# Second layer of an audio tower: a new order of the small pieces beside the heads, and one rounding copy per head

**Profile.** The page is one execution under the profiler, slowest core; times in us unless marked ns, Lnnn a source line. Parts: engine busy times, 40 slices in busy tenths (PEclk is TensorE's granted clock), DMA queues, the critical chain, the costliest instruction groups (busy, mean ns, idle before and its releaser), DMA issues. The chain is left out here.

```text
span 1774.9 us, 25299 instructions
## 1 busy us (share of the span) xinstructions
PE 1381.2 (78%) x8844; PEld 972.1 (55%) x8844; DVE 1051.4 (59%) x2381; ACT 806.7 (45%) x1706; POOL 340.1 (19%) x380
## 2 busy tenths in 40 slices
PE   4689888988988881899993399889789789609920
PEld 3556556656655540788882255556556556408820
DVE  5566675666666543133332267877878878516768
ACT  1255454454545640322220387777777778303300
POOL 0000100000010003355431000303203202225620
PEclk8899999999999985899996579897898897759965
DMA  4000011000001010444310121322322221028867
GB/s 158 1 6 30 19 41 32 22 28 21 31 19 40 29 43 17 142 128 132 123 41 18 35 54 42 103 72 70 102 68 68 78 67 60 26 100 268 266 203 242
DMA packets 140874, 135.07 MB, mean 76 GB/s; under 512 B 58945, under 2 KB 124934, under 8 KB 138569
## 3 DMA queue, kind: packets, MB, share of 16 engines
q1 hardware_dynamic: 125244, 88.46, 17.2%
q0 software_dynamic: 14928, 40.40, 6.8%
q10 hardware_dynamic: 576, 4.58, 0.7%
HBM read 78.89 MB, written 62.96 MB: 80 GB/s over the span
## 5 line engine op out<-in xcount | busy, mean ns | idle before, releaser
L756 DVE TENSOR_REDUCE negm<-ps 128x3 f32<-128x1113 f32 x128 | 168.2, 1314 | 79.5 <-PE ps L487 78.7
L642 ACT ACTIVATE pT<-ps 128x384 f32<-128x384 f32 x306 | 139.7, 491 | 158.1 <-PE ps L506 157.4
L1528 ACT ACTIVATE wide<-wide,negm 124x371 bf16<-124x371 bf16 x384 | 208.1, 632 | 3.4 <-DVE negm L1625 3.4
L1518 ACT CAST wide<-ps 124x372 bf16<-124x372 f32 x384 | 156.6, 492 | 56.7 <-PE ps L1363 55.6
L1625 DVE TENSOR_REDUCE negm<-wide 124x3 f32<-124x1113 bf16 x128 | 166.8, 1303 | 6.6 <-ACT wide L1518 6.5
L504 PE MATMUL ps<-wide 99*128 99x384 bf16 x384 | 131.2, 342 | 24.0 <-ACT pT L642 18.6
L484 PE MATMUL ps<-wide 96*128 96x371 bf16 x384 | 111.1, 338 | 29.3 <-DVE negm L756 28.0
L1376 PEld LDWEIGHTS ps<-cb,wide 124*124 124x124 bf16 (+1 forms) x1152 | 89.2, 154 | 54.0 <-issue 30.3
L1376 PE MATMUL ps<-cb,wide 124*124 124x124 bf16 (+1 forms) x1152 | 111.4, 246 | 8.1 <-DVE qr L1636 4.1
L379 POOL DMA_INDIRECT slots<-xg,slotu x96 | 95.8, 998 | 96.7 <-DVE slotu L1723 69.0
L1634 DVE COPY qr<-ps 124x744 bf16<-124x744 bf16 x128 | 68.8, 537 | 74.8 <-PE ps L1376 74.5
(11 more groups left out here) (303 smaller groups left out, 2881.4 us busy)
## 6 DMA issues: line engine op xcount, KB each, us to landing
wide<-parts SPq DMA_DIRECT2D x23, 640.0 KB, 4.8
wide<-w_expert SPq DMA_DIRECT2D x32, 384.0 KB, 3.9
slots<-cin SPq DMA_DIRECT2D x8, 1060.0 KB, 5.3
big<-slots SPq DMA_DIRECT2D x32, 265.0 KB, 4.4
parts<-zero SPq DMA_DIRECT2D x32, 256.0 KB
raw<-qkv_flat SPq DMA_DIRECT2D x24, 184.5 KB
halves<-xg SPq DMA_DIRECT2D x8, 512.0 KB
parts<-zero SPq DMA_DIRECT2D x32, 115.0 KB
```

The lines of the kernel that those rows point to most:

```text
L642: act.activation(probs0[x % PROBS][:, t, :], ps[:, 3 + c % 2, 0:SP], ACT.Exp, scale=SCALE).then_inc(s_exp, 1)
L756: dve.tensor_reduce(negm[:, :, h], ps[:, 0:3, 0:S], AX, ALU.max, negate=True).then_inc(s_max, 1)
L1518: act.copy(rounded[:, x % 2, j, :], ps[0:HP, SCORED[j], 0:HQ]).then_inc(s_rnd, 1)
L1528: act.activation(probs[:, x % 2, j, 0:S], rounded[:, x % 2, j, 0:S], ACT.Exp, bias=negm[0:HP, j, x % H:x % H + 1], scale=1.0).then_inc(s_e ...
```

**Starting point.**

| | before |
|---|---|
| median of 3 runs | 1773.35 us (1773.1 to 1776.36) |
| profiled execution, own time | 1776.7 us |
| profiled execution, span | 1774.9 us |
| TensorE matmul busy | 1381.2 us (78%) |
| VectorE busy | 1051.4 us (59%) |
| ScalarE busy | 806.7 us (45%) |
| TensorE busy, 1050 to 1500 us | 401.1 us of 450 |
| rounding copies of the second layer | 1006.5 to 1520.0 us |

**Reference program.**

```python
def _L1_attn_ref(x, conv_w, pe_w, qkv_w, out_w):
    ...
    xs = xs + xs @ pe_w.T
    qkv = (xs @ qkv_w.T).reshape(b, s, 3, d)
    qkv = jnp.transpose(qkv, (0, 2, 1, 3))
    q = qkv[:, 0].reshape(b, h, s, hd).astype(jnp.bfloat16)
    ...
    scores = jnp.einsum('bhqd,bhkd->bhqk', q, k) / scale
    attn = jax.nn.softmax(scores, axis=-1)
    o = jnp.einsum('bhqk,bhkd->bhqd', attn, v)
    o = jnp.transpose(o, (0, 2, 1, 3)).reshape(b, s, d).astype(jnp.float32)
    return o @ out_w.T

def _L1_ffn_ref(hidden_states, gate_w, w_gate_up, w_down, shared_w_gate_up, shared_w_down):
    ...
    logits = x @ gate_w.T
    probs = jax.nn.softmax(logits, axis=-1)
    topk_w, topk_idx = jax.lax.top_k(probs, K)
    ...
```

**Change tried.**

- The last projection to q and k (`qk2`) moves from slot 5 to slot 8, `qk1` from 5 to 6, `qk0` from 4 to 5; `v2` comes in slot 3 ahead of `v` in slot 4.
- The convolution's third tap moves to slot 1 of VectorE, the projection added to it (`pe`) from slot 1 to slot 2, and the rows of the sequence behind (`o`) from slots 2 and 3 to slots 3 and 4.
- The statistics and the normalized rows of the next sequence move from slots 14 and 15 to slots 5 and 9. GpSimd's two short pieces change places.
- The router's marks come behind the copy of the gathered keys; the one-hot part becomes a piece of its own in slot 13, placing goes to slot 14 and the copy of the values to slot 15. The four staging pieces have the slots 13, 14, 15 and 15.
- The three score matmuls go to adjacent banks 0, 1, 2, signal once, and wait once for the rounding of the head before; ScalarE rounds all 124x1116 scores in one copy. The spare banks are 5 and 6.

The diff, cut to its core:

```diff
@@ -1219,10 +1218,10 @@
         HEADS_ALL = NB * H
-        USES = (("tr0", 1), ("tr1", 1), ("pe0", 1), ("pe1", 1), ("o0", -1), ("o1", -1), ("o2", -1), ("v", 1),
-                ("v2", 1), ("qk0", 1), ("qk1", 1), ("qk2", 1), ("t0", -1), ("t1", -1), ("p0", -1), ("p1", -1),
+        USES = (("tr0", 1), ("tr1", 1), ("pe0", 1), ("pe1", 1), ("o0", -1), ("o1", -1), ("v2", 1), ("o2", -1),
+                ("v", 1), ("qk0", 1), ("qk1", 1), ("t0", -1), ("t1", -1), ("p0", -1), ("p1", -1), ("qk2", 1),
                 ("x0", -1), ("x1", -1), ("g", -1), ("sg0", -1), ("sg1", -1), ("d0", -1), ("d1", -1),
-                ("cnt", -1), ("st0", 1), ("st1", 1), ("st2", 1), ("st3", 1))
+                ("st0", 1), ("st1", 1), ("cnt", -1), ("st2", 1), ("st3", 1))
         number = {}
@@ -1249,10 +1248,10 @@
         def spare(n):
-            return ps[:, (2, 6)[n % 2], :]
+            return ps[:, 5 + n % 2, :]
 
         def spare_bf(n, rows, cols):
-            return banks_bf((2, 6)[n % 2], rows, cols)
+            return banks_bf(5 + n % 2, rows, cols)
 
@@ -1357,11 +1356,12 @@
                     r = 32 * (h % QUAD)
+                    if x:
+                        pe.wait_ge(s_rnd, x)
                     for j in range(NJ):
-                        if x:
-                            pe.wait_ge(s_rnd, NJ * (x - 1) + j + 1)
-                        pe.matmul(ps[0:HP, SCORED[j], 0:HQ], qks[b % 2][r:r + 32, g, 0, j * HP:(j + 1) * HP],
-                                  qks[b % 2][r:r + 32, g, 1, :], start=True, stop=True).then_inc(s_u1, 1)
+                        mm = pe.matmul(ps[0:HP, j, 0:HQ], qks[b % 2][r:r + 32, g, 0, j * HP:(j + 1) * HP],
+                                       qks[b % 2][r:r + 32, g, 1, :], start=True, stop=True)
+                    mm.then_inc(s_u1, 1)
 
@@ -1416,7 +1416,7 @@
                             rows_to_columns(xn, q, f"tr{k}", k)
-                    if slot == 1 and here(q):
+                    if slot == 2 and here(q):
                         pe.wait_ge(s_cv, 3 * KC * (q + 1))
@@ -1424,20 +1424,20 @@
                             mm.then_inc(s_made, 1)
-                    if slot == 2 and here(r):
-                        for j in range(2):
-                            back_to_rows(r, j)
                     if slot == 3 and here(r):
-                        back_to_rows(r, 2)
+                        back_to_rows(r, 0)
+                        back_to_rows(r, 1)
                     if slot == 3 and here(q):
                         pe.wait_ge(s_xs, KC * (q + 1))
+                        project(q, "v2", xsT, w_qkv1, (2,), 2 * C, 3 * C)
+                    if slot == 4 and here(r):
+                        back_to_rows(r, 2)
+                    if slot == 4 and here(q):
                         project(q, "v", xsT, w_qkv1, (0, 1), 2 * C, 3 * C)
-                    if slot == 4 and here(q):
-                        project(q, "v2", xsT, w_qkv1, (2,), 2 * C, 3 * C)
+                    if slot == 5 and here(q):
                         project(q, "qk0", xsT, w_qkv1, (0,), 0, 2 * C)
-                    if slot == 5 and here(q):
+                    if slot == 6 and here(q):
                         project(q, "qk1", xsT, w_qkv1, (1,), 0, 2 * C)
-                        project(q, "qk2", xsT, w_qkv1, (2,), 0, 2 * C)
                     if slot == 6 and here(r):
@@ -1451,6 +1451,8 @@
                         project(r, "p1", xnT, w_out1, (2,), 0, C)
+                    if slot == 8 and here(q):
+                        project(q, "qk2", xsT, w_qkv1, (2,), 0, 2 * C)
                     if slot == 9 and here(r):
@@ -1473,7 +1475,11 @@
                             mm.then_inc(s_made, 1)
-                    if slot == 13 and here(r):
+                    if slot == 13 and here(q):
+                        stage(q, 0)
+                    if slot == 14 and here(q):
+                        stage(q, 1)
+                    if slot == 14 and here(r):
                         pe.wait_ge(s_took, r + 1)
@@ -1484,12 +1490,8 @@
                         mm.then_inc(s_made, 1)
-                    if slot == 13 and here(q):
-                        stage(q, 0)
-                    if slot == 14 and here(q):
-                        stage(q, 1)
+                    if slot == 15 and here(q):
                         stage(q, 2)
-                    if slot == 15 and here(q):
                         stage(q, 3)
@@ -1511,17 +1513,16 @@
                         return
-                    for j in range(NJ):
-                        act.wait_ge(s_u1, NJ * x + j + 1)
-                        if x >= 2:
-                            act.wait_ge(s_exp1, NJ * (x - 2) + j + 1)
-                        act.copy(rounded[:, x % 2, j, :], ps[0:HP, SCORED[j], 0:HQ]).then_inc(s_rnd, 1)
+                    act.wait_ge(s_u1, x + 1)
+                    if x >= 2:
+                        act.wait_ge(s_exp1, NJ * (x - 1))
+                    act.copy(rounded[:, x % 2, :, :], ps[0:HP, 0:NJ, 0:HQ]).then_inc(s_rnd, 1)
 
...
                     act.wait_ge(s_max1, x + 1)
-                    act.wait_ge(s_rnd, NJ * (x + 1))
+                    act.wait_ge(s_rnd, x + 1)
                     if x >= 2:
@@ -1540,19 +1541,19 @@
                     if slot == 3 and here(q):
-                        n = made(q, "v")
+                        n = made(q, "v2")
                         if q:
                             act.wait_ge(s_q1w, 48 * q)
+                        act.copy(qkvb[:, 2, 2, :], spare(n)[:, 0:C]).then_inc(s_v1c, 1)
+                    if slot == 4 and here(q):
+                        n = made(q, "v")
                         act.copy(qkvb[:, 0:2, 2, :], spare(n).rearrange("p (t c) -> p t c", t=2)
                                  ).then_inc(s_v1c, 1)
-                    if slot == 4 and here(q):
-                        n = made(q, "v2")
-                        act.copy(qkvb[:, 2, 2, :], spare(n)[:, 0:C]).then_inc(s_v1c, 1)
-                    if slot in (4, 5) and here(q):
-                        for t in ((0,), (1, 2))[slot - 4]:
-                            n = made(q, f"qk{t}")
-                            act.copy(qkvb[:, t, 0:2, :].rearrange("p s c -> p (s c)"), spare(n)
-                                     ).then_inc(s_q1c, 1)
+                    if slot in (5, 6, 8) and here(q):
+                        t = (5, 6, 8).index(slot)
+                        n = made(q, f"qk{t}")
+                        act.copy(qkvb[:, t, 0:2, :].rearrange("p s c -> p (s c)"), spare(n)
+                                 ).then_inc(s_q1c, 1)
                     if slot == 6 and here(r):
@@ -1607,6 +1602,12 @@
                     if here(r):
+                        pool.wait_ge(s_mv3, NT * (r + 1))
+                        pool.tensor_scalar(vare3[:, :], mv3[:, :, 1], LN_EPS, 1.0, ALU.add, ALU.mult
+                                           ).then_inc(s_va3, 1)
+                        pool.wait_ge(s_va3, r + 1)
+                        pool.tensor_tensor(rstd3[:, :], vare3[:, :], half, ALU.pow).then_inc(s_rs3, 1)
+                    if here(r):
                         pool.wait_ge(s_slots, NB * 16)
@@ -1686,6 +1687,9 @@
                     dve.tensor_copy(xg[:, :, C], token[:, :]).then_inc(s_rt, 1)
+
+                def one_hot(r):
+                    at = RT * r
                     for k in range(TOPK):
@@ -1730,7 +1734,8 @@
                         dve.wait_ge(s_cinD, q + 1)
-                        for tap in range(3):
+                    if at in (0, 1) and here(q):
+                        for tap in ((0, 1), (2,))[at]:
                             for k in range(KC):
@@ -1739,17 +1744,20 @@
                                                              ALU.mult, ALU.add).then_inc(s_cv, 1)
-                    if at == 1 and here(q):
+                    if at == 2 and here(q):
                         dve.wait_ge(s_cv, 3 * KC * (q + 1))
...
                                               ).then_inc(s_xs, 1)
-                    if at == 2 and here(r):
+                    if at == 3 and here(r):
                         divide(r, 0)
                         divide(r, 1)
-                    if at == 3 and here(r):
+                    if at == 4 and here(r):
                         divide(r, 2)
+                    if at == 5 and here(m):
+                        dve.wait_ge(s_hin, 32 * (m + 1))
+                        statistics(hin, m, stat, mv, s_st2, s_mv2)
                     if at == 6 and here(r):
@@ -1771,6 +1779,11 @@
                                               ALU.subtract, ALU.mult).then_inc(s_xn3, 1)
+                    if at == 9 and here(m):
+                        dve.wait_ge(s_rs2, m + 1)
+                        for t in range(NT):
+                            dve.tensor_scalar(xn[:, t, :], hin[:, t, :], mv[:, t, 0:1], rstd[:, t:t + 1],
+                                              ALU.subtract, ALU.mult).then_inc(s_xn2, 1)
                     if at == 10 and here(r):
```

(30 more changed lines are left out.)

**Outcome.** Slower: a run takes 2.8% more time than it did.

The changed kernel takes 1825.01 us (median of 4 runs, 1815.5 to 1831.87) against 1774.86 us: a ratio of 1.0276, with a 95% interval from 1.0244 to 1.0309. It is slower by about 50 us. The span of the profiled execution grew from 1774.9 to 1822.6 us, by 47.7 us: 2.2 us before the first exponential of the second layer, 40.3 us between its first and its last, 5.2 us after the last.

The account below looks back on a forecast made before the run. TensorE, busy some 89% of the second layer, was taken to bound it, with ScalarE just behind. Per round 9.6 us lost, 6.3 gained and 0.3 lost made 3.6, over seven rounds 25 us: 1798 us, range 1757 to 1828.

Parts of the forecast that it names:

- the gathering has no slack and slot 12 would wait 9.6 us a round: Second layer, slot 12: with qk2 copied 10 us later, ScalarE waits for gathered rows until 1265.9, losing 9.6 us a round.
- TensorE's wait for the router's marks would give back 3.2 us a round: Second layer: the new deal removes TensorE's waits for the router's marks, 22.5 us over seven rounds.
- the convolution's wait (2 us) and the earlier normalized rows (1 us) would give back 3 us a round: Second layer: TensorE's convolution waits, 13.8 us over seven rounds, vanish; normalized rows ready earlier give another 1 us a round.
- slots with late scores would cost 0.3 us a round: Second layer: heads whose scores now come late add about 0.3 us a round.
- one copy is neutral: Second layer, ScalarE's rounding: one copy takes 1.0 to 1.1 us but starts some 0.4 us later; zero in sum.
- ScalarE sets the pace and all 55.6 us in which it waits for scores come back: Strongest opposite case: 7.9 us a round returns beside 3.2 for marks, outweighing the gathering by 1.5: 1763 us; faster 0.25.
- The sum: Second layer: 9.6 us a round lost against 6.3 gained, plus 0.3; 3.6 us times seven rounds is 25 us slower.

**Why the direction was right and the size too small.**

The prediction was 1798 us, slower by 25 us; the kernel became slower by 50 us (1825.01 against 1774.86 us). A round below is the time for one sequence, in 16 slots of one head each; seven rounds prepare a sequence ahead. **The main cause of the measured outcome is the last q/k projection, which moved from slot 5 to slot 8.** Its result goes out to HBM and is gathered back by six transfers before slot 12 can go on. With the three q/k projections put back in their old slots, and all else of the change kept, the wait for the gathered rows of the later sequences was gone but for 3.0 us in one round, and the kernel took 1791.23 us: 34 of the 50 us. With the last of the three moved alone in the kernel before, the wait appeared (some 10 us a round) and 1776.84 us became 1801.31.

- **That the gathering has no slack and slot 12 would wait 9.6 us a round:** right. The path from the end of the copy to the rows took 22.25 us in one round, where 22.4 had been taken; ScalarE stood for 9.44 us in it and 9.8 us on average over seven rounds, and slot 12 grew by 9.4 us.
- **That TensorE's wait for the router's marks would give back 3.2 us a round:** right in the changed kernel, but not as a gain of its own. Slots 13 to 15 shrank by 3.8 us, from 14.8 to 11.0. Yet with the late projection alone they shrank by 4.4 us, since VectorE made the marks during the stall. And with the marks dealt out alone the kernel took 1776.83 us, ratio 1.0013 (0.9994 to 1.0031). There TensorE idled 1.9 us a round less and was busy 1.9 us a round more for the same matmuls, because its granted clock fell, on average over the round from 0.875 to 0.844.
- **That the convolution's wait (2 us) and the earlier normalized rows (1 us) would give back 3 us a round:** wrong, and the first of the two steps that failed. Slots 0 to 2 shrank by 1.1 us only, and in part because the first two pieces that turn the output rows back, eight matmuls of 1.04 us together, left them for slot 3. Slots 0 to 4 together took 23.5 us before and after, though `qk0` had left them too. TensorE's wait for the convolution went from 13.8 to 0.6 us, but it turned into waits for VectorE's copies of the heads' data, 18.4 us after against 7.4 before. Each slot's VectorE pieces stand ahead of the next head's copies, so a tap taken out of one slot delays the head of the next. With only the convolution dealt out the kernel took 1783.26 us, 0.5% slower than before. For the rows of the next sequence TensorE had waited 3.3 us in the whole layer of the kernel before, 0.5 us a round, and not 1:

```profile
PE ps L1341 <- DVE three L1816: 3.3, 3, 1.3
```

- **That slots with late scores would cost 0.3 us a round:** wrong, the second step. Slots 3 to 8 grew by 2.4 us. TensorE is busy there for 0.8 us more (23.4 against 22.6), since the eight matmuls named above now stand in them, and idle for 1.7 us more (2.0 against 0.3). The spare banks are handed on in one fixed order, and `v2` now stands right behind the two row pieces, whose bank VectorE's division has to empty first: 8.9 us in six rounds, 1.5 us a round, a wait that the kernel before did not have and that stayed at 8.9 us with the q/k projections put back. Another 0.5 us a round (3.1 us in six rounds) is the transposing of the output rows, waiting for the copy of `qk1`. These two waits are read from the traces; no run took them away alone. With the last projection late alone in the kernel before, slots 3 to 8 took 22.3 us, no more than before.
- **That one copy is neutral:** right alone (1778.25 us, ratio 1.0002), but in the new order with the projections back it cost about 13 us by the medians: 1791.23 us with one copy and 1778.0 with three, with intervals that just touch. Runs at the same mean granted clock differ by 1 to 5 us only; the rest goes with the clock, which was at 0.863 or less in five of nine runs with one copy and in two of ten with three. Of the changed kernel's own four runs, one at 0.866 took 1815.5 us and three at 0.853 to 0.854 took 1824.4 to 1831.87.
- **That, on the other side, ScalarE sets the pace and all 55.6 us in which it waits for scores come back:** this was the case for a faster kernel, and it did not happen; the wait grew to 61.1 us.
- **The sum:** by slots the forecast was 9.6 - 6.3 + 0.3 = 3.6 us a round (its parts of 2.0, 3.2 and 1 add up to 6.2, not 6.3), and measured were 9.4 (slot 12) - 3.8 (13 to 15) - 1.1 (0 to 2) + 2.4 (3 to 8) - 0.7 (9 to 11) = 6.2 us. The large term, slot 12, was right; what gives time back, less the new waits, came to 3.2 us instead of 6.0. The runs split the same 6.2 us another way. All of the change without the late projections made the round 0.3 us longer (67.2 against 66.9), where the forecast had it 6.0 shorter. Adding the late projections made it 5.9 us longer (73.1), not 9.6, since slots 13 to 15 became 2.0 us and slots 3 to 11 1.5 us shorter with it. So two errors of the forecast offset each other in part, and that it came as near as half of the measured change was in part luck. The seven rounds with a sequence ahead made 41.9 us, the last gave back 1.6, together the 40.3 us between the first and the last exponential; the 7.4 us before and after them were in no term.

The 17.4 us in which the six gathering transfers are issued are long for what they move. In the kernel before, the writing transfers, with rows of 512 bytes, had been issued in at most 5.39 us for some 556 KB (two of 192 and one of 172.5 KB); the gathering ones move about as much in pieces of 96 bytes. The Trainium skill, page "DMA: Bandwidth & Descriptors", section "Why small descriptors are slow (HBM only)", names a fixed cost per packet and per descriptor. The two durations (5.39 and 17.4 us) agree with that, though no run here changed the size of the pieces.

**What to carry to other kernels.**

Before a producer is moved later in a software-pipelined order, measure the whole path from it to its consumer, transfers included, and compare it with the distance that is left. Here some 22.4 us fitted seven slots and did not fit four. A wait of the busiest engine is a gain only if the work ahead of it disappears: moved pieces take their cost into the slot where they land, through the program order of another engine, through the order of shared banks, or through the clock. A stall can also hide other work, so its price is not its length: here waits of 9.8 and 10.1 us a round made the round 5.9 us longer in the new order and 3.7 in the old one. So try each part of a new deal alone: here none of the four parts that were tried alone in the kernel before (the late projection, the single copy, the convolution, the marks) made it faster.

**What the runs showed of the hardware that was not expected.**

- Fewer waits did not keep TensorE's clock up. With the marks dealt out its idle time fell from 7.7 to 5.8 us a round and its mean granted clock from 0.875 to 0.844; in slots 14, 15 and 0 of one round it ran at 0.50 (1.2 GHz) for 14.5 us, of which it was busy for 13.0. The Trainium skill, page "TensorE: Matmul & The Clock Gate", section "What's actually happening", says that activity releases the throttle; in this stretch the clock stayed low although the engine was busy for most of it, and the measurement decides.
- One copy of 1,116 columns from PSUM took 1.09 us, and three overlapping ones of 372 columns 1.21 us together. One instruction instead of three saved 0.12 us, and a plain head became 0.11 us longer (2.67 against 2.56 us). In this form the copy waits for all three score matmuls and the next scores for the whole copy; which of the two lengthens the head no run separated.
- The late projection cost less in the kernel before (1.5%) than the step from the changed kernel with the projections back to the changed kernel itself (from 1.0076 to 1.0276, 2.0%), though the wait was as long. In the kernel before, VectorE made the router's marks, and TensorE waited its 3.2 us for them, while ScalarE stood.
